# Layer 2's graph messages as three f16 products of high and low halves

## The chip, the cores and the metric
The kernel runs on one core of a Trainium2 chip. The metric is the device time of one execution in microseconds (us), lower is better. Beside it stands a profile of one execution on the same core. Engines: PE is TensorE's matmuls (PEld its weight loads), DVE is VectorE, ACT is ScalarE, POOL is GpSimd, SP is SyncE.

## The reference
A graph block with 6250 nodes of 256 features and 200000 weighted edges sorted by destination. The input is normalised; then a branch of two graph convolutions and a branch of linear attention are added; then a layer of 8 experts is added. The part that the change touches is the sum over edges, done once in each of two layers:

```python
def _gcn_conv(x, edge_index, edge_weight, W, b):
    ...
    norm = dis[row] * ew * dis[col]
    h = x @ W.T
    msg = h[row] * norm[:, None]
    out = jax.ops.segment_sum(msg, col, num_segments=n)
    return out + b

x = _block(x, edge_index, edge_weight, ln6_g, ln6_b, W6, b6)     # layer 1
x = _block(x, edge_index, edge_weight, ln7_g, ln7_b, W7, b7)     # layer 2
return x @ Wp.T + bp
```
The expert layer: `gelu(x W1[e] + b1[e]) W2[e] + b2[e]` for every one of 8 experts, weighted by a mask of the two best. All inputs and outputs are f32.

## The kernel before
Nodes lie in W = 49 windows of 128. Edges lie in 1563 chunks of 128, 32 to a window. Because edges are sorted by destination, nearly all edges of a window's nodes lie in the window's own 32 chunks and 2 more on either side; a window so has 36 *uses* of chunks (29 in the last), and the few edges outside go through a short extra loop (`over`), one round in each layer with this input.

One use is three steps. (1) POOL gathers the 128 source rows of the chunk from a table in HBM into a slot of `gs` (an indirect DMA of 128 KB, L612). (2) DVE makes the chunk's *one-hot* `ss`, 128 edges by 128 nodes, holding an edge's weight in the column of its destination (`scatter_group`, L1274 to L1282, four to a group, U = 4). (3) PE multiplies: `acc` (PSUM bank 0) += ss^T gs, 128 x 256, in f32 (`messages`, L1673 to L1683).

`gs` has 32 slots, so POOL can run up to a window ahead of PE. Before a gather it waits until its slot's last use is done (semaphore `main_used`). `ss` has 18 slots, so DVE runs some groups ahead of PE. PE waits for a group's one-hots (`main_set`) and for each chunk's gather (`main_in`).

Layer 1's window (PE L1742, DVE L1331, ACT L780) weaves the messages with attention, the layer norms and the making of layer 2's table: `next_h` multiplies by W7 into bank 7, ACT's `next_h_scaled` (L764) scales it by `dis` into `u4`, and SP stores `u4` twice, in the table `h2_d` that POOL gathers from in layer 2 and in `self2_d` for the self loops. In layer 1, 3 of 32 chunks a window come from a block gathered ahead (`stash`), so POOL gathers 29. After layer 1, POOL's `gathers(1, ...)` waits until the whole of `h2_d` is stored (semaphore `table`).

Layer 2's window (PE L1839, DVE L1436, ACT L830) has 8 slots. In each, PE does a group of four uses (two groups in the last slot), the first product of one expert (`hidden`, 24 f16 matmuls), and the second product of the expert before (`expert_out`, 12 f16 matmuls). Between the two, ACT does the gelu and a high half, and DVE the low half (`hidden_low`, L1429). The experts already run on *halves*: a value is a high f16 part and the f16 rest, and a product is high x high, high x low and low x high, three f16 matmuls (`HALVES`). Each engine runs its own program in the order written; nothing is scheduled.

Of the kernel before, what the change touches and what calls it, by code (L numbers as in the profile page):

```python
# [24 lines left out]
P = 128  # L25
# [43 lines left out]
Z_UP, W_UP, H_UP = 1024.0, 1024.0, 256.0  # L69
HALVES = ((0, 0), (0, 1), (1, 0))  # L70
# [36 lines left out]
def gps_kernel(nc, x, src_cols, dst_cols, ew_cols, dst_rows, vecs, W6T, W7T, WpT, Wq, Wk, Wv, Wm, W1, W2,  # L107
               ln_cols, mix_cols, Wg, bg, eW, eb1, eb2, out):
    with ExitStack() as ctx:
# [45 lines left out]
        wq = sb("wq", [P, KB, D]); wk = sb("wk", [P, KB, D]); wv = sb("wv", [P, KB, D]); wm = sb("wm", [P, KB, D])  # L155
# [29 lines left out]
        dis = sb("dis", [P, W + 1])  # L185
# [40 lines left out]

        flat_gs = gs[:, :, :].rearrange("p a b -> p (a b)")
# [99 lines left out]
        def _(sp):  # L327
# [110 lines left out]
            def window1(w, first=False, last=False):  # L438
# [22 lines left out]
                sp.dma_start(h2_d[bass.ds(here, P), :], u4[:, :]).then_inc(s["h2_out"], 16)  # L461
# [10 lines left out]
            sp.dma_start(rows(h2_d, W), u4[:, :]).then_inc(s["h2_out"], 16)  # L472
# [150 lines left out]
        def _(act):  # L623
# [268 lines left out]
        def _(dve):  # L892
# [124 lines left out]
            def over_index(turn, n, t):  # L1017
# [3 lines left out]
                def done(i):  # L1021
# [21 lines left out]
                dve.tensor_scalar(so[:, :], iw_o[:, :], dst_f[:, bass.ds(c, 1)], ew[:, bass.ds(c, 1)],  # L1043
                                  ALU.is_equal, ALU.mult).then_inc(links, 1)
# [20 lines left out]
            def over_rows(turn):  # L1065

                n = over_count(dve)
                with dve.Fori(0, n, 1) as t:
                    dve.wait_ge(s["over_used"], turn * n + t + 1)
                    dve.wait_ge(s["over_old"], ((turn - 1) * n + t) * 16 + 16)  # L1070
                    dve.tensor_tensor(over_new[:, :], wide(4), over_old[:, :], ALU.add).then_inc(links, 1)
# [202 lines left out]
            def scatter_group(v, k, at, uses=USES):  # L1274
# [4 lines left out]
                for u in range(k * U, min(k * U + U, uses)):  # L1279
                    c = bass.ds(at + (FRONT + u - SIDE), 1)  # L1280
                    m = dve.tensor_scalar(ss[:, u % S_SLOTS, :], iw[:, :], dst_all[:, c], ew_all[:, c], ALU.is_equal, ALU.mult)  # L1281
# [49 lines left out]
            def window1(w, first=False, last=False):  # L1331
# [56 lines left out]
                scatter_group(v_next, 0, at_next)  # L1388
# [8 lines left out]
            scatter_group(W * USES, 1, 0)  # L1397
            x1_rows(W - 1)
            z1_rows(tc, W - 1)
            scatter_group(W * USES, 2, 0)  # L1400
            scatter_group(W * USES, 3, 0)
# [34 lines left out]
            def window2(w, msgs=True, epilogue=True, last=False):  # L1436
# [5 lines left out]
                for k in range(PIECES if epilogue else NE - LATE):  # L1442
# [8 lines left out]
                    if msgs and k + 4 < GROUPS:  # L1451
                        scatter_group(v, k + 4, at, uses)
# [4 lines left out]
                    if msgs and not last and k == 5:  # L1457
                        dve.wait_ge(s["main_set"], v + USES)
                        set_window(1, w + 1, w + 1)
                        scatter_group(v_next, 0, at_next)  # L1460
                    if msgs and not last and k == 6:
                        scatter_group(v_next, 1, at_next)
                    if msgs and not last and k == 7:
                        scatter_group(v_next, 2, at_next)
# [468 lines left out]
```

## Time and profile before

| | us |
|---|---|
| median of 3 runs (4052.08 to 4053.39) | 4053.29 |
| the profiled execution | 4052.22 |
| its span, first to last instruction | 4050.5 |
| PE busy in the span | 3729.5 (92%) |
| POOL busy | 2997.1 (74%) |
| DVE busy | 2619.1 (65%) |
| ACT busy | 1285.1 (32%) |

The page's share of an engine is a mean over three stages: a preparation to about 222 us, layer 1 to about 2010 us, and layer 2 from the first gather of its table at 2032 us. A line can be a helper's: every f32 or f16 matmul has L1531, and the tile names tell which (`bank<-gs,ss` are the messages, `bank<-experts,w` and `bank<-w,experts` the experts). An f32 matmul shows as two records, a f16 one as one. The idle time before an instruction and what ended it stand in brackets.

### The profile page before, as it was taken

The page shows a single profiled execution, that of the slowest core. Times are in us where ns is not written, and L with a number is a line of the kernel's source. Part 1 is how long each engine was busy: PE and PEld are TensorE (multiplying, and loading weights), DVE is VectorE, ACT ScalarE, POOL GpSimd, SP SyncE. Part 2 cuts the span into 40 slices and gives each one's busy share as a digit, 9 for nine tenths or more (in the row PEclk, how much of TensorE's full clock was granted, in tenths as well). Part 3 has the DMA queues.
Part 4 walks back from the last instruction along what each step waited for, and adds up shares of the span by engine and source line. Part 5 has one row for each costly group of instructions (what it writes and reads, how often), then busy time and mean ns, then how long its engine had stood idle before and what let it go on. Part 6 is the DMA issues. An engine that isn't in the chain of part 4 may idle for free.

```text
span 4050.5 us, 90462 instructions
## 1 busy us (share of the span) xinstructions
PE 3729.5 (92%) x27277; PEld 3101.9 (77%) x27277; DVE 2619.1 (65%) x9622; ACT 1285.1 (32%) x3560; POOL 2997.1 (74%) x3162
## 2 busy tenths in 40 slices
PE   4969888899889989898889999999999999999999
PEld 3747666676667666776678888888888888888887
DVE  7846666666666666666756666666666666666664
ACT  3712222222222222222233333333333333333334
POOL 7767777777777777777677777777777777777773
PEclk9978998988988888988899999999999999999999
DMA  9865554555555544554444444343444444434442
GB/s 313 256 207 154 154 149 145 150 153 148 150 146 153 152 147 144 153 154 146 129 117 119 120 116 119 116 119 115 119 116 119 116 119 116 119 116 119 116 118 63
DMA packets 309764, 567.26 MB, mean 140 GB/s; under 512 B 65193, under 2 KB 208580, under 8 KB 309700
## 3 DMA queue, kind: packets, MB, share of 16 engines
q0 software_dynamic: 150144, 410.19, 35.7%
q1 hardware_dynamic: 159556, 156.37, 11.7%
q8 instruction: 21, 0.34, 0.0%
q14 instruction: 43, 0.35, 0.0%
HBM read 500.30 MB, written 66.00 MB: 140 GB/s over the span
## 4 chain that ended last, share of the span: by engine, by line
PE 69%; DMA 14%; POOL 7%; issue 4%; DVE 3%; SPq 1%; DVEq 1%; ACT 0%; POOLq 0%
PE bank L1531 68%; DMA gs<-h_d,src_row 13%; POOL gs L612 4%; PE bank L1564 2%; DVE ss L1281 1%; SPq L334 1%; POOL t_a L583 0%; POOL t_c L583 0%; POOL u L583 0%; POOL hT L583 0%; SPq L346 0%; DVEq L1281 0%; DVE rstd L870 0%; DVE rstd L872 0%; DVE rstd L871 0%
## 5 line engine op out<-in xcount | busy, mean ns | idle before, releaser
L612 POOL DMA_INDIRECT gs<-h_d,src_row x2979 | 2843.9, 955 | 907.8 <-issue 555.9
L1531 PE MATMUL bank<-gs,ss 128*128 128x256 f32 x7028 | 1875.6, 405 | 207.0 <-DMA gs<-h_d,src_row 156.6
L1531 PEld LDWEIGHTS bank<-gs,ss 128*128 128x128 f32 x7028 | 1283.4, 197 | 602.9 <-DMA gs<-h_d,src_row 319.6
L1281 DVE TENSOR_SCALAR ss<-iw,dst_all,ew_all 128x128 f32<-128x128 f32 x3514 | 978.7, 361 | 73.9 <-PE bank L1531 59.9
L851 ACT ACTIVATE bank<-bank,eb1c 128x128 f32<-128x128 f32 x1616 | 448.9, 341 | 697.1 <-PE bank L1531 682.3
L1531 PE MATMUL bank<-w,experts 128*128 128x128 f16 x9696 | 608.7, 219 | 0.0
L1531 PEld LDWEIGHTS bank<-w,experts 128*128 128x128 f16 x9696 | 572.7, 98 | 40.4 <-issue 16.6
L1531 PE MATMUL bank<-experts,w 128*128 128x256 f16 x4848 | 587.9, 273 | 6.3 <-DVE w L1432 6.3
L1432 DVE SCALAR_TENSOR_TENSOR w<-bank,w 128x512 f16<-128x512 f32 x404 | 278.2, 689 | 483.9 <-ACT w L854 483.9
L1531 PEld LDWEIGHTS bank<-experts,w 128*128 128x128 f16 x4848 | 459.2, 98 | 64.1 <-DVE w L1432 7.7
L1426 DVE SCALAR_TENSOR_TENSOR u<-bank,mask_c,u 128x256 f32<-128x256 f32 x404 | 192.8, 477 | 115.5 <-PE bank L1531 113.6
L854 ACT ACTIVATE w<-bank 128x512 f16<-128x512 f32 x404 | 241.2, 597 | 13.1
L767 ACT ACTIVATE u<-bank,dis 128x256 f32<-128x256 f32 x50 | 23.7, 473 | 546.7 <-PE bank L1531 546.7
L1531 PE MATMUL bank<-w,zT 128*128 128x256 f32 x396 | 139.9, 490 | 0.9 <-ACT zT L736 0.5
L1564 PE MATMUL bank<-ident,u 128*128 128x128 f32 x626 | 113.5, 276 | 19.7 <-DVE u L888 7.0
L1343 DVE TENSOR_SCALAR t_a<-bank 128x256 f32<-128x256 f32 x49 | 20.8, 424 | 170.1 <-PE bank L1531 170.1
L834 ACT COPY xT<-bank 128x256 f32<-128x256 f32 x50 | 18.6, 372 | 342.7 <-PE bank L1564 292.9
L1249 DVE TENSOR_TENSOR prod<-bank,ohhi 128x441 f32<-128x441 f32 x49 | 30.3, 619 | 145.3 <-PE bank L1531 145.3
L761 ACT ACTIVATE gs<-gs,vals 128x255 f32<-128x255 f32 x147 | 77.4, 589 | 135.5 <-DVE vals L1253 135.5
L1531 PEld LDWEIGHTS bank<-w,zT 128*128 128x128 f32 x396 | 100.9, 255 | 22.9 <-ACT zT L726 0.9
L1564 PEld LDWEIGHTS bank<-ident,u 128*128 128x128 f32 x626 | 82.4, 143 | 39.6 <-issue 13.9
L870 DVE TENSOR_TENSOR rstd<-rstd 128x1 f32<-128x1 f32 x591 | 95.1, 161 | 22.9 <-DVE rstd L868 0.3
(318 smaller groups left out, 3366.0 us busy)
## 6 DMA issues: line engine op xcount, KB each, us to landing
gs<-h_d,src_row POOLq DMA_INDIRECT x2979, 2.7
gs<-stash_d SPq DMA_DIRECT2D x49, 384.0 KB, 4.6
hself<-self_d SPq DMA_DIRECT2D x99, 128.0 KB
u<-in_x SPq DMA_DIRECT2D x98, 128.0 KB
slo<-slo_d SPq DMA_DIRECT2D x49, 192.0 KB, 4.1
ew_in<-in_eW SPq DMA_DIRECT2D x49, 168.0 KB, 4.0
out<-u SPq DMA_DIRECT2D x51, 128.0 KB
h_d<-u SPq DMA_DIRECT2D x50, 128.0 KB
```

Of the source, the lines that this page charges most:

```text
L334: sp.dma_start(xh[:, i:i + XG, :], x[i * P:(i + XG) * P, :].rearrange("(t p) d -> p t d", p=P)).then_inc(s["x_first" if i < X_FIRST * XG e ...
L612: pool.indirect_dma_start(gs[:, n, :], None, table[:, :], bass.IndirectOffsetOnAxis(ap=src_row[:, c:c + 1], axis=0), element_offset=P * D) ...
L761: act.activation(row, row, ACT.Identity, scale=vals[:, j, 0:1], bias=vals[:, j, 1:2])
L851: act.activation(hid[e % 2][:, j, :], hid[e % 2][:, j, :], ACT.Gelu, scale=1.0 / (Z_UP * W_UP), bias=eb1c[:, e, j:j + 1]).then_inc(s["act_ ...
L854: act.activation(hT_part[e % 2][0][:, :, :], hid[e % 2], ACT.Copy, scale=H_UP).then_inc(s["h_high"], 1)
L870: ch.link(dve.tensor_tensor(t, y, y, ALU.mult))
L1249: dve.tensor_tensor(prod[:, :, :].rearrange("p (j a) w -> p j a w", j=STASH), found, ohhi[:, :, :].unsqueeze(2).to_broadcast([P, STASH, 3, ...
L1281: m = dve.tensor_scalar(ss[:, u % S_SLOTS, :], iw[:, :], dst_all[:, c], ew_all[:, c], ALU.is_equal, ALU.mult)
L1426: dve.scalar_tensor_tensor(out=u8[:, :], in0=wide((7, 5)[e % 2]), scalar=mask_c[:, e:e + 1], in1=u8[:, :], op0=ALU.mult, op1=ALU.add).then ...
L1432: dve.scalar_tensor_tensor(out=hT_part[e % 2][1][:, :, :], in0=hid[e % 2], scalar=H_UP, in1=hT_part[e % 2][0][:, :, :], op0=ALU.mult, op1= ...
L1531: return pe.matmul(out_ap, lhsT, rhs, start=first, stop=last, **kw)
L1564: m = pe.transpose(half(b)[:, k, :], src[:, k * P:(k + 1) * P], ident[:, :])
```

## The change
Only layer 2's messages change.
- The table `h2_d` stores each row of 256 values as 256 high f16 halves and 256 low ones, in the same 1024 bytes. ACT makes the high half into a new tile `h2_tile` ahead of `u4`, scaled by 1024 more; DVE makes the low half (`h2_low`) once `u4` is written; SP stores `h2_tile` after both.
- Edge weights are split once into high and low f16 halves (`edges_split`), in the room of two weight tiles that are done by then.
- One DVE operation makes both one-hots of a chunk, 2 x 128 f16 in the room of the 128 f32 (`halves=True`), in place of a `tensor_scalar`.
- PE does a use as three f16 matmuls (high x high, high x low, low x high). The first two uses of layer 2's first window, which are empty, are left out (`skip`).
- The scale is taken out in the read of the accumulator (`dis_down`), and in the extra loop.

POOL's program is the same, and a gather moves the same bytes.

```diff
             def next_h_scaled(w):
                 act.wait_ge(s["h7_ps"], w + 1)
                 act.wait_ge(s["h2_out"], 32 * w)
+                act.activation(h2_halves[:, 0, :], wide(7), ACT.Copy, scale=dis_up[:, bass.ds(w, 1)])
                 act.activation(u4[:, :], wide(7), ACT.Copy, scale=dis[:, bass.ds(w, 1)]).then_inc(s["h2_done"], 1)
...
                 sp.wait_ge(s["h2_done"], w + 1)
-                sp.dma_start(h2_d[bass.ds(here, P), :], u4[:, :]).then_inc(s["h2_out"], 16)
+                sp.wait_ge(s["h2_low"], w + 1)
+                sp.dma_start(h2_d[bass.ds(here, P), :], h2_tile[:, :]).then_inc(s["h2_out"], 16)
...
-            def scatter_group(v, k, at, uses=USES):
+            def scatter_group(v, k, at, uses=USES, halves=False):
...
+                    if halves:
+                        m = dve.scalar_tensor_tensor(out=ss_halves[:, u % S_SLOTS, :, :],
+                                                     in0=iw[:, :].unsqueeze(1).to_broadcast([P, 2, P]), scalar=dst_all[:, c],
+                                                     in1=edge_halves[:, :, c].to_broadcast([P, 2, P]),
+                                                     op0=ALU.is_equal, op1=ALU.mult)
+                    else:
+                        m = dve.tensor_scalar(ss[:, u % S_SLOTS, :], iw[:, :], dst_all[:, c], ew_all[:, c], ALU.is_equal,
+                                              ALU.mult)
...
+            def edges_split():
+
+                dve.tensor_scalar(dis_up[:, :], dis[:, :], ROW_UP, None, ALU.mult)
+                dve.tensor_scalar(dis_down[:, :], dis[:, :], 1.0 / (ROW_UP * EDGE_UP), None, ALU.mult)
+                high, low, whole = edge_halves[:, 0, 0:FRONT + NCOL], edge_halves[:, 1, 0:FRONT + NCOL], ew_all[:, 0:FRONT + NCOL]
+                ch.link(dve.tensor_scalar(high, whole, EDGE_UP, None, ALU.mult))
+                ch.link(dve.scalar_tensor_tensor(out=low, in0=whole, scalar=EDGE_UP, in1=high, op0=ALU.mult, op1=ALU.subtract))
+                dve.sem_inc(s["gate"], 1)
+
+            def h2_low(w):
+                dve.wait_ge(s["h2_done"], w + 1)
+                dve.scalar_tensor_tensor(out=h2_halves[:, 1, :], in0=wide(7), scalar=dis_up[:, bass.ds(w, 1)],
+                                         in1=h2_halves[:, 0, :], op0=ALU.mult, op1=ALU.subtract).then_inc(s["h2_low"], 1)
...
             for k in range(4):
                 scatter_group(0, k, 0)
+            edges_split()
             over_rows(1)
...
-                    m = mm(acc, ss[:, u % S_SLOTS, :], gs[:, n, :], u == 0, True, skip_group_check=True)
-                    m.then_inc(s["main_used"], 1 if u + 1 < uses else USES - u)
+                    if layer:
+                        for b, a in HALVES:
+                            m = mm(acc, ss_halves[:, u % S_SLOTS, b, :], gs_halves[:, n, a, :], u == skip and (b, a) == HALVES[0], True,
+                                   skip_group_check=True)
+                    else:
+                        m = mm(acc, ss[:, u % S_SLOTS, :], gs[:, n, :], u == 0, True, skip_group_check=True)
+                    m.then_inc(s["main_used"], (1 if u + 1 < uses else USES - u) + (skip if u == k * U + skip else 0))
...
                 pe.wait_ge(s["yT_set"], m + 1)
                 pe.wait_ge(s["h2_done"], m + 1)
+                pe.wait_ge(s["h2_low"], m + 1)
                 by_rows(7, zT, w6, s["h6_ps"])
```

DVE in the loop of layer 2, the start of a window: a group of one-hots (`ss`), then the low half of an expert's hidden rows (`w`, which is `hT_part`). Before:

```order
L1281 ISA [waits main_used]
L1281 TENSOR_SCALAR ss<-iw,dst_all,ew_all 128x128
L1281 ISA
L1281 TENSOR_SCALAR ss<-iw,dst_all,ew_all 128x128
L1281 ISA
L1281 TENSOR_SCALAR ss<-iw,dst_all,ew_all 128x128
L1281 ISA
L1281 TENSOR_SCALAR ss<-iw,dst_all,ew_all 128x128
L1431 ISA
L1432 SCALAR_TENSOR_TENSOR w<-bank,w 128x512 [waits h_high]
```
The same place after (`wkv` holds the edge halves):

```order
L1301 ISA [waits main_used]
L1301 SCALAR_TENSOR_TENSOR ss<-iw,dst_all,wkv 128x256
L1301 ISA
L1301 SCALAR_TENSOR_TENSOR ss<-iw,dst_all,wkv 128x256
L1301 ISA
L1301 SCALAR_TENSOR_TENSOR ss<-iw,dst_all,wkv 128x256
L1301 ISA
L1301 SCALAR_TENSOR_TENSOR ss<-iw,dst_all,wkv 128x256
L1474 ISA
L1475 SCALAR_TENSOR_TENSOR w<-bank,w 128x512 [waits h_high]
```
Nothing moved; each one-hot is twice as wide and has another form.

DVE at the end of layer 1, between the norm of the last window's rows (`u`) and the norm of its attention rows (`st<-bank`). Before:

```order
L888 TENSOR_SCALAR u<-u,mv,rstd 128x255 [waits dve_links]
L1281 TENSOR_SCALAR ss<-iw,dst_all,ew_all 128x128 [waits main_used]
L1281 TENSOR_SCALAR ss<-iw,dst_all,ew_all 128x128 x3
L1281 TENSOR_SCALAR ss<-iw,dst_all,ew_all 128x128 [waits main_used]
L1281 TENSOR_SCALAR ss<-iw,dst_all,ew_all 128x128 x3
L879 BN_STATS st<-bank 128x6 [waits mn_tp,m_ps]
```
And after (`h_tile` is `h2_tile`):

```order
L900 TENSOR_SCALAR u<-u,mv,rstd 128x255 [waits dve_links]
L1301 SCALAR_TENSOR_TENSOR ss<-iw,dst_all,wkv 128x256 [waits main_used]
L1301 SCALAR_TENSOR_TENSOR ss<-iw,dst_all,wkv 128x256 x3
L1328 SCALAR_TENSOR_TENSOR h_tile<-bank,dis_up,h_tile 128x256 [waits h2_done]
L1301 SCALAR_TENSOR_TENSOR ss<-iw,dst_all,wkv 128x256 [waits main_used]
L1301 SCALAR_TENSOR_TENSOR ss<-iw,dst_all,wkv 128x256 x3
L891 BN_STATS st<-bank 128x6 [waits mn_tp,m_ps]
```
The low half of the last rows of the table stands between two groups of one-hots, and the norm behind it now comes after a wait for ACT. In the other windows of layer 1 the low half stands at the window's end, ahead of the next read of the accumulator.

## Rows read from the trace of the kernel before

**Rows 1.** Busy us by stretch: PE, PEld, DVE, ACT, POOL, then granted clock, DMA, GB/s.
```profile
320.00:1990.00 1670.00, 1489.77 (x6903) 1144.38 (x6904) 1123.42 (x4596) 384.07 (x998) 1267.02 (x1323) 0.89 0.51 149
2100.00:3950.00 1850.00, 1834.79 (x17332) 1625.74 (x17331) 1155.33 (x3836) 691.83 (x2032) 1401.22 (x1474) 1.00 0.41 118
```
**Rows 2.** POOL's waits, 2100 to 3950 us: us in total, times, longest.
```profile
POOL gs L612 <- issue: 287.6, 944, 0.3
POOL gs L612 <- PE bank L1531: 161.5, 530, 0.3
```
**Rows 3.** All of line L612 in layer 2: ns min/median/max, first and last start.
```profile
L612 POOL DMA_INDIRECT gs<-h_d,src_row x1563: 942/947/1077, 2032.5 to 3994.3; - x196
...
DMA to landing us min/median/max: 2.7/2.8/3.1
```
**Rows 4.** Timeline of POOL, the last two gathers: start, us, what, [idle before].
```profile
3993.04 0.94 POOL L612 DMA_INDIRECT gs<-h_d,src_row  x1 [0.30 <-PE bank L1531]
3994.29 0.95 POOL L612 DMA_INDIRECT gs<-h_d,src_row  x1 [0.30 <-issue]
```
**Rows 5.** Timeline of PE in a window of layer 2, and the next window's wait.
```profile
2639.02 0.70 PE L1531 MATMUL bank<-gs,ss 128*128 128x256 f32 x2 [0.46 <-DMA gs<-h_d,src_row]
...
2649.54 1.47 PE L1531 MATMUL bank<-experts,w 128*128 128x256 f16 x12
2650.85 1.89 PE L1531 MATMUL bank<-gs,ss 128*128 128x256 f32 x8
2652.58 1.50 PE L1531 MATMUL bank<-w,experts 128*128 128x128 f16 x24
2653.98 1.48 PE L1531 MATMUL bank<-experts,w 128*128 128x256 f16 x12
...
2679.28 0.70 PE L1531 MATMUL bank<-gs,ss 128*128 128x256 f32 x2 [0.47 <-DMA gs<-h_d,src_row]
```
**Rows 6.** Timeline of DVE in the same window.
```profile
2643.32 0.47 DVE L1426 SCALAR_TENSOR_TENSOR u<-bank,mask_c,u 128x256 f32<-128x256 f32 x1
2643.71 1.11 DVE L1281 TENSOR_SCALAR ss<-iw,dst_all,ew_all 128x128 f32<-128x128 f32 x4
...
2648.14 1.11 DVE L1281 TENSOR_SCALAR ss<-iw,dst_all,ew_all 128x128 f32<-128x128 f32 x4
2649.16 0.42 DVE L1468 TENSOR_TENSOR u<-bank,u 128x256 f32<-128x256 f32 x1
...
2653.17 0.68 DVE L1432 SCALAR_TENSOR_TENSOR w<-bank,w 128x512 f16<-128x512 f32 x1
```
**Rows 7.** Lines L1281 and L1455 in layer 2: ns min/median/max of one.
```profile
L1281 DVE TENSOR_SCALAR ss<-iw,dst_all,ew_all x1664: 327/341/570, 2100.7 to 3949.0; 128x128 f32<-128x128 f32 x185
...
L1455 DVE SCALAR_TENSOR_TENSOR hself<-hself,dis,vec x47: 470/476/480, 2101.7 to 3944.3; 128x256 f32<-128x256 f32 x47
```
**Rows 8.** Timeline around two long gathers of layer 1.
```profile
588.59 0.42 DVE L1385 TENSOR_TENSOR t_c<-u,vec 128x256 f32<-128x256 f32 x1
588.64 1.20 POOL L612 DMA_INDIRECT gs<-h_d,src_row  x1 [0.30 <-PE bank L1531]
...
684.47 0.30 DVE L1241 TENSOR_TENSOR ohhi<-iota_p,shi 128x147 f32<-128x147 f32 x1
...
684.64 1.36 POOL L612 DMA_INDIRECT gs<-h_d,src_row  x1 [0.30 <-issue]
684.69 0.50 DVE L1359 SCALAR_TENSOR_TENSOR experts<-ew_in,experts 128x336 f32 x1
```
**Rows 9.** Timeline between the layers.
```profile
2026.87 0.47 ACT L767 ACTIVATE u<-bank,dis 128x256 f32<-128x256 f32 x1 [2.16 <-PE bank L1531]
...
2031.26 0.94 POOL L597 DMA_INDIRECT go<-h_d,idx_o  x1 [20.49 <-issue]
```
**Rows 10.** Timeline of DVE at the start of layer 1.
```profile
234.96 0.42 DVE L1071 TENSOR_TENSOR over_new<-bank,over_old 128x256 f32<-128x256 f32 x1 [13.76 <-DMA over_old<-self_d]
```
**Rows 11.** Timeline of PE in the last window with messages.
```profile
3995.54 1.89 PE L1531 MATMUL bank<-gs,ss 128*128 128x256 f32 x8
```

More of the change, by code:

```diff
@@ L471, in _ @@
             sp.wait_ge(s["h2_done"], W + 1)
[L472 removed]
+            sp.wait_ge(s["h2_low"], W + 1)
+            sp.dma_start(rows(h2_d, W), h2_tile[:, :]).then_inc(s["h2_out"], 16)
             sp.dma_start(rows(self2_d, W), u4[:, :]).then_inc(s["h2_out"], 16)
@@ L1042, in over_index @@
                 dve.wait_ge(links, done(8))
-                dve.tensor_scalar(so[:, :], iw_o[:, :], dst_f[:, bass.ds(c, 1)], ew[:, bass.ds(c, 1)],
-                                  ALU.is_equal, ALU.mult).then_inc(links, 1)
+                if turn == 2:
+                    dve.scalar_tensor_tensor(out=so_halves, in0=iw_o[:, :].unsqueeze(1).to_broadcast([P, 2, P]),
+                                             scalar=dst_f[:, bass.ds(c, 1)],
+                                             in1=edge_halves[:, :, bass.ds(c + FRONT, 1)].to_broadcast([P, 2, P]),
+                                             op0=ALU.is_equal, op1=ALU.mult).then_inc(links, 1)
+                else:
+                    dve.tensor_scalar(so[:, :], iw_o[:, :], dst_f[:, bass.ds(c, 1)], ew[:, bass.ds(c, 1)],
+                                      ALU.is_equal, ALU.mult).then_inc(links, 1)
                 return w
@@ L1070, in over_rows @@
                     dve.wait_ge(s["over_old"], ((turn - 1) * n + t) * 16 + 16)
-                    dve.tensor_tensor(over_new[:, :], wide(4), over_old[:, :], ALU.add).then_inc(links, 1)
+                    dve.scalar_tensor_tensor(out=over_new[:, :], in0=wide(4), scalar=1.0 / (ROW_UP * EDGE_UP) if turn == 2 else 1.0,
+                                             in1=over_old[:, :], op0=ALU.mult, op1=ALU.add).then_inc(links, 1)
                     over_index(turn, n, t + 1)
@@ L1387, in window1 @@
                 set_window(0, w + 1, w + 1)
-                scatter_group(v_next, 0, at_next)
+                scatter_group(v_next, 0, at_next, halves=last)
+                h2_low(w)
                 assert tc.n == (L1_FIRST if first else L1_LINKS), tc.n
@@ L1451, in window2 @@
                     if msgs and k + 4 < GROUPS:
-                        scatter_group(v, k + 4, at, uses)
+                        scatter_group(v, k + 4, at, uses, halves=True)
                     if msgs and k == 3:
@@ L1500, in window2 @@
                     dve.wait_ge(s["self_set"], W + w + 1)
-                    dve.scalar_tensor_tensor(out=u7[:, :], in0=acc, scalar=dis[:, bass.ds(w + 1, 1)], in1=hself[:, :],
+                    dve.scalar_tensor_tensor(out=u7[:, :], in0=acc, scalar=dis_down[:, bass.ds(w + 1, 1)], in1=hself[:, :],
                                              op0=ALU.mult, op1=ALU.add).then_inc(s["acc_read"], 1)
                     if not last:
-                        scatter_group(v_next, 3, at_next)
+                        scatter_group(v_next, 3, at_next, halves=True)
                     dve.wait_ge(s["acc_read"], W + w + 1)
@@ L1671, in _, with messages @@
             m.then_inc(s["deg_fold"], 1)
-            def messages(layer, w, k, uses=USES):
+            def messages(layer, w, k, uses=USES, skip=0):
                 pe.wait_ge(s["main_set"], (layer * W + w) * USES + (k * U + U))
-                for u in range(k * U, min(k * U + U, uses)):
+                for u in range(k * U + skip, min(k * U + U, uses)):
                     ahead, n = divmod(u - SIDE, CH)
@@ L1807, in _ @@
             n = over(2)
-            messages(1, 0, 0)
+            messages(1, 0, 0, skip=SIDE)
             over_done(2, n)
```

34 lines of the change are left out of this document (24 added, 10 removed).

## The prediction
> **What bounds the kernel now.** I read the busy shares by stretch first, because layer 1 and layer 2 are different programs. In layer 2, the only stretch where the messages change, PE is busy 1834.79 of 1850 us and POOL 1401.22 of 1850 [rows 1]. That looks like a kernel bound by PE, and the change shortens PE's work. So the next view is POOL's waits: before each gather POOL idles, put down to "issue" or to PE, but the longest idle of either kind is 0.3 us [rows 2]. A wait for PE that is never longer than the idle with no wait is no wait. The last gathers show the undisturbed rhythm: starts 1.25 us apart, 0.95 of work and 0.30 of idle [rows 4]. Over all of layer 2, 1563 gathers run from 2032.5 to 3994.3 us [rows 3], which is 1961.8 / 1562 = 1.256 us each. POOL runs back to back from the first gather to the last. PE's view agrees: it waits 0.46 us for a gather at 2639.02 and 0.47 at 2679.28, the same place one window later [rows 5]. The period is 40.26 us, against 32 x 1.25 = 40.0 for a window's 32 gathers, and PE works 39.8 of it. So both are full, but POOL sets the pace and PE follows with 1% to spare. In layer 1 the gathers keep the same pace (the stretch holds 1267.02 us of POOL in 1670, the same 76%) while PE is busy 1489.77 of 1670 [rows 1], with more to spare.
>
> **What is left over in the gather's rhythm.** 1.256 - 1.25 = 0.006 us each, 9.3 us in layer 2. It comes from single longer gathers, up to 1077 ns [rows 3]. Two places of layer 1 show what lengthens them [rows 8]. The gather at 588.64 took 1.20, 0.25 too long; a VectorE operation with both inputs in SBUF (L1385, 128x256) ran from 588.59 to 589.01. 589.01 - 0.25 - 588.64 = 0.12: at 0.12 us after its start the gather needs something that VectorE holds, and gets it when the operation ends. The gather at 684.64 took 1.36, 0.41 too long; L1359, also with two SBUF inputs, ended at 685.19, and 685.19 - 0.41 - 684.64 = 0.14. So a VectorE operation of this kind under way at that instant delays the gather by its remaining time, and on POOL's path a delay is a delay of the kernel.
>
> **The change, part by part.**
> *PE, messages of layer 2.* A use is two f32 passes now: 8 records in 2652.58 - 2650.85 = 1.73 us, 0.432 a use. After, it is three f16 matmuls of 256 columns, which the experts have: 12 in 2650.85 - 2649.54 = 1.31, 0.109 each, 0.328 a use [rows 5]. A window's 36 uses save 3.8 us, and PE falls to 36.0 of 40.3. On the path: nothing, since POOL does not wait for PE. What PE gains it waits for gathers.
> *VectorE, the one-hots: the term that decides.* The four of a group start 0.255 us apart now (2648.14 to 2649.16 is four). The new one is a 128x256 operation with a column scalar and two SBUF inputs, iw and the edge halves. L1455 has this form and takes 476 ns [rows 7]; back to back such records follow 0.39 apart (2643.32 to 2643.71) [rows 6]. VectorE's own work rises by 36 x 0.135 = 4.9 us a window, from 1155.33 / 1850 x 40.26 = 25.1 to 30, hidden under POOL's 40. But each holds what the gather needs. The old hold, worked out from the 9.3 us: 1757 one-hots (48 windows of 36, one of 29) of hold h, met by a need every 1.25 us, delay by 1757 h^2 / (2 x 1.25); h = 0.115 us. The new hold: between 256 elements (0.42 us, L1385) and 336 (0.50, L1359) lie 80 elements and 0.08 us [rows 8], so 256 elements stream for 0.26 us, and 0.25 of L1385 was seen to be held. I take 0.27. Four holds 0.39 apart span 3 x 0.39 + 0.27 = 1.44 us, so about one need falls into each group. Its mean delay is three holds of 0.27^2 / 2 plus the piece of the fourth inside 1.25 us (0.018), over 1.25: 0.102 us. Groups: 48 x 9 + 8 = 440. 440 x 0.102 = 45 us, less the 9.3 that go: +36 us. Bounds: below, the new operation holds nothing, -9 us; above, a group's four holds run together (a rival below), +349. Between them I take the row of the same size, L1385. That gathers and groups meet at random is assumed; if a slot's phase is fixed, each of nine groups costs 0 to 0.27 every window, and their sum strays by some 25 us.
> *Layer 1, every window.* ScalarE gets a second activation (L767 has 0.47) and VectorE one more operation from PSUM (as L1426, 0.47 [rows 6]), on which PE's next sums and SP's store of the table wait. Queued behind it on VectorE: the next window's accumulator read. Layer 1's PE idles 180 of 1670 us, about 4 us in a window of 29 gathers, and POOL runs up to a window ahead; so nothing, or 1 us a window (49 us) if that cover were gone.
> *Splitting the edges, once.* Two passes over 1576 columns, about 3.5 us, lie where VectorE waits 13.76 us for a DMA at 234.96 [rows 10]. They hold the gathers' resource like the one-hots, up to 1.6 us at a stretch: +1.
> *From layer 1 to layer 2.* POOL idles 20.49 us until the table is written; here one activation and one VectorE operation join the chain, behind ScalarE's 0.47 us at 2026.87 [rows 9] and ahead of the store: 0.47 + 0.48, +1. VectorE's later norm starts some 4 us late, but feeds only PE, which is behind POOL here anyway.
> *The end.* The gather before the last starts at 3993.04 [rows 4] and lands 2.8 us later [rows 3], at 3995.8. PE began the last full group at 3995.54 [rows 11] and reached that gather's use at about 3996.8; now it waits there instead and is done about 1 us sooner: -1. If PE enters the tail at a lower granted clock (0.89 in layer 1, where it has pauses, 1.00 in layer 2 [rows 1]), up to 5 us are lost.
> *Sum.* The profiled execution took 4052.22 us, 1.07 below the median of 4053.29, so one stands for the other. 4053 + 36 + 1 + 1 - 1 = 4090; I say 4089.
>
> **Rivals.**
> *No more hold than now.* The in1 of the new operation is one column spread over 128; if that is held no longer than a scalar, or the groups fall between the needs, the time is 4045 (no delays at all) to 4061. For it: most two-input operations miss the instant. Against: L1385 and L1359.
> *The holds run together.* Then a group blocks for 1.44 us, each group delays a gather by 1.44 - 1.25 / 2 = 0.815, and 440 x 0.815 - 9 = +349: 4402. For it: at 684.64 the gather was due as L1241 ended (684.77), L1359 had begun at 684.69, and the gather did not get in between [rows 8]. Against: four one-hots overlap today (341 ns records [rows 7], 0.255 apart) and no gather of layer 2 exceeds 1077 ns. The Trainium skill, page SBUF — State Buffer, section "Who interferes with whom", says that such an operation takes the port pair it shares with GpSimd for its whole instruction and that the other side blocks fully. By that a hold would be 0.476 and a group 1.65 us long, and the time 4495; the 0.42 us record at 588.59 bears out the blocking, and no row yet the whole length.
> *PE is the bound after all.* Then 3.8 us x 48.8 windows come back: 4053 - 185 = 3868. For it: 99% busy. Against: POOL's 0.3 us.
> *VectorE comes late for PE.* In slot 1 its hidden_low ends at 2653.85 and PE's matmul on it starts at 2653.98 [rows 5, 6]: 0.13 to spare. Each group is now 0.54 longer. Eight slots at 0.54 and 1.7 for PE coming earlier in one make 6 us against PE's slack of 5; the 1 us over costs 49: about 4138.
>
> **Chances.** Forecast 0.60, own range 4065 to 4115; no more hold 0.18; holds together 0.12; VectorE late 0.05; PE the bound 0.05. 0.2% is 8 us, about what a measurement can tell from no change: faster is PE's case and the lower end of "no more hold", 0.08; the same 0.17; slower 0.75. The range runs from 4052 to 4125: it leaves out the case of 4402, PE's case and a part of the others.
>
> **What would show it.** Right: gathers of layer 2 at 1.275 to 1.285 us each, many with 0.1 to 0.3 us on top, and their idle still 0.30; messages' uses at 0.33 us and PE about 88% busy, waiting for gathers in most slots; new one-hots of 0.48, 0.39 apart. Wrong: gathers at 1.256 or less (no hold), many above 1.5 (holds together), POOL idle over 0.3 before a gather (PE or VectorE late), or a window shorter than 40 us.

## The result, and the profile after

| | before | after |
|---|---|---|
| median, us | 4052.68 (4 runs, 4051.5 to 4053.39) | 4139.99 (4 runs, 4136.61 to 4145.67) |
| ratio | | 1.0217, 95% interval 1.0205 to 1.0229 |
| profiled execution, its span, us | 4052.22, 4050.5 | 4140.12, 4138.4 |
| last gather of layer 1 to the first of layer 2's table, us (starts) | 22.7 | 24.8 |
| first to last gather of layer 2, us (starts) | 1961.8 | 2049.7 |
| last gather to the end of the span, us | 56.2 | 58.0 |

The kernel is 87 us slower where 36 were forecast. The stretch of layer 2's gathers grew by 87.9 us, and the rest cancels: 2.1 between the layers and 1.8 at the end against 3.4 that the first gather came earlier and 0.6 in layer 1.

The first view is the one that named the bound, PE and POOL by stretch (columns as in [rows 1]: PE, PEld, DVE, ACT, POOL, granted clock, DMA share, GB/s), the second POOL's waits over 2100 to 4050 us as in [rows 2].
```profile
2100.00:3950.00 1850.00, 1658.38 (x18157) 1429.58 (x18155) 1313.15 (x3664) 661.77 (x1944) 1420.73 (x1410) 0.98 0.39 112
```
```profile
POOL gs L623 <- issue: 326.0, 1070, 0.3
POOL gs L623 <- PE bank L1574: 126.7, 416, 0.3
```
PE fell from 1834.79 to 1658.38 us of 1850, 90%. POOL is busier with fewer gathers: 1410 in place of 1474. And it still never idles for more than 0.3 us before one. So POOL is still the bound, nobody keeps it waiting, and each gather takes longer. All of layer 2's gathers in one row say how much (busy us, mean ns, then the idle time before them), for the kernel before and the one after:
```profile
L612 POOL DMA_INDIRECT gs<-h_d,src_row x1563 | 1486.9, 951 | 476.2 <-issue 306.2 <-PE bank L1531 170.0
```
```profile
L623 POOL DMA_INDIRECT gs<-h_d,src_row x1563 | 1574.8, 1008 | 476.2 <-issue 343.1 <-PE bank L1574 133.1
```
The idle time is the same to the tenth, 476.2 us. The busy time rose by 87.9 us, which is the whole growth of layer 2. The row that answers to [rows 3] shows the kind of growth: the median is as before, the longest went from 1077 ns to 1809.
```profile
L623 POOL DMA_INDIRECT gs<-h_d,src_row x1563: 942/946/1809, 2030.7 to 4080.3; - x196
```
The timeline of DVE and POOL shows single cases (start, us, engine, line). First, one that is not delayed and one that is:
```profile
3962.15 1.72 DVE L1301 SCALAR_TENSOR_TENSOR ss<-iw,dst_all,wkv 128x256 f16<-128x256 f32 x4 [0.97 <-PE bank L1574]
3962.22 0.94 POOL L623 DMA_INDIRECT gs<-h_d,src_row  x1 [0.30 <-PE bank L1574]
...
2673.56 1.66 DVE L1301 SCALAR_TENSOR_TENSOR ss<-iw,dst_all,wkv 128x256 f16<-128x256 f32 x4
2673.65 1.20 POOL L623 DMA_INDIRECT gs<-h_d,src_row  x1 [0.30 <-issue]
```
Call the moment at which a gather wants the resource that it shares with DVE its *need*, and the time in which a DVE operation keeps it a *hold*. The prediction read the need at 0.12 and 0.14 us after a gather's start; 0.125 fits the rows below. At 3962.35 the group's first one-hot had run for 0.20 us, and the gather passed. At 2673.78 it had run for 0.22, and the gather was held for 0.25, to 2674.03, where that one-hot ends (2673.56 + 0.48). So a one-hot holds from some 0.2 us after its start to its end, about 0.27 of 0.48 us, as forecast. Over all of layer 2 the beginning of the hold is not sharp. Of the needs that fell into one one-hot's record alone, none of the 81 less than 0.14 us after its start was held, all 224 from 0.22 us on were, and between the two 56 of 103. Two cases are not like the first two:
```profile
2669.61 1.67 DVE L1301 SCALAR_TENSOR_TENSOR ss<-iw,dst_all,wkv 128x256 f16<-128x256 f32 x4
2670.54 1.55 POOL L623 DMA_INDIRECT gs<-h_d,src_row  x1 [0.30 <-issue]
```
```profile
2640.94 1.66 DVE L1301 SCALAR_TENSOR_TENSOR ss<-iw,dst_all,wkv 128x256 f16<-128x256 f32 x4
2641.15 1.08 POOL L623 DMA_INDIRECT gs<-h_d,src_row  x1 [0.30 <-PE bank L1574]
2642.52 0.48 DVE L1498 SCALAR_TENSOR_TENSOR hself<-hself,dis,vec 128x256 f32<-128x256 f32 x1
2642.54 1.28 POOL L623 DMA_INDIRECT gs<-h_d,src_row  x1 [0.30 <-issue]
```
At 2670.54 the need came in the third one-hot (2670.40 to 2670.88) and was met at the end of the fourth, 0.60 late: two holds ran together. At 2642.54 the group was over, but `hself`'s operation, which also reads two SBUF tiles, followed at once and held the gather for 0.33. It is no chance meeting: the gather before, at 2641.15, was held by the group's first one-hot and let go at its end, 0.48 after the group's start. From there the next need follows in 0.95 + 0.30 = 1.25 us, at 1.73, and `hself`'s operation runs from 1.58 to 2.06. The same pair stands one window later at 2682.92 and 2684.24.

The delays of all 1563 gathers can be put down in this way. A gather's record less 0.947 is its delay, and in layer 2 start + 0.125 + delay falls within 0.03 us on the end of a DVE operation in nearly every case. Counted from 0.03 us each:

| released at the end of | times | us |
|---|---|---|
| the one-hot in progress | 288 | 51.7 |
| the one-hot after it (two holds together) | 34 | 20.9 |
| `hself`'s operation, L1498 | 47 | 17.7 |
| other operations | 41 | 6.0 |
| all, after | 410 | 96.3 |
| all, before | 102 | 7.6 |

### The profile page after: what moved, and what is told of

It reads as the page before. It is cut to its first block, busy times and chain, and to the rows that moved or that the text cites. A ratio compares the mean times of both kernels' runs of the same rounds, so it can differ in the third digit from the quotient of the medians.

```text
span 4138.4 us, 94265 instructions
## 1 busy us (share of the span) xinstructions
PE 3601.2 (87%) x29029; PEld 2952.0 (71%) x29029; DVE 2875.7 (69%) x9676; ACT 1303.3 (31%) x3610; POOL 3084.4 (75%) x3162
## 4 chain that ended last, share of the span: by engine, by line
PE 53%; DMA 18%; DVE 10%; POOL 7%; issue 7%; ACT 2%; DVEq 1%; SPq 1%; POOLq 0%; ACTq 0%
PE bank L1574 51%; DMA gs<-h_d,src_row 17%; POOL gs L623 7%; PE bank L1607 2%; DVE ss L1301 2%; ACT bank L863 1%; DVE ss L1306 1%; DVE w L1475 1%; DVE rstd L882 1%; DVE rstd L883 1%; DVE rstd L884 1%; ACT w L866 1%; DVE st L891 1%; DVEq L1301 1%; SPq L343 0%
## 5 line engine op out<-in xcount | busy, mean ns | idle before, releaser
L623 POOL DMA_INDIRECT gs<-h_d,src_row x2979 | 2931.3, 984 | 907.7 <-issue 583.6
L1574 PE MATMUL bank<-gs,ss 128*128 128x256 f16 (+1 forms) x8779 | 1699.3, 333 | 345.9 <-DMA gs<-h_d,src_row 297.0
L1574 PEld LDWEIGHTS bank<-gs,ss 128*128 128x128 f16 (+1 forms) x8779 | 1128.3, 139 | 766.2 <-DMA gs<-h_d,src_row 496.7
L1301 DVE SCALAR_TENSOR_TENSOR ss<-iw,dst_all,wkv 128x256 f16<-128x256 f32 x1757 | 732.2, 479 | 54.0 <-PE bank L1574 46.8
L1574 PE MATMUL bank<-experts,w 128*128 128x256 f16 x4848 | 622.5, 283 | 70.2 <-DVE w L1475 70.2
L1574 PEld LDWEIGHTS bank<-experts,w 128*128 128x128 f16 x4848 | 477.8, 102 | 146.3 <-issue 69.0
L1306 DVE TENSOR_SCALAR ss<-iw,dst_all,ew_all 128x128 f32<-128x128 f32 x1757 | 487.9, 363 | 7.2 <-DVE iw L1312 5.6
L866 ACT ACTIVATE w<-bank 128x512 f16<-128x512 f32 x404 | 241.2, 597 | 12.8
L778 ACT ACTIVATE h_tile<-bank,dis_up 128x256 f16<-128x256 f32 x50 | 23.7, 474 | 539.3 <-PE bank L1574 539.3
L1328 DVE SCALAR_TENSOR_TENSOR h_tile<-bank,dis_up,h_tile 128x256 f16<-128x256 f32 x50 | 24.2, 484 | 239.1 <-ACT u L779 239.1
```

The lines of the kernel that those rows point to most:

```text
L623: pool.indirect_dma_start(gs[:, n, :], None, table[:, :], bass.IndirectOffsetOnAxis(ap=src_row[:, c:c + 1], axis=0), element_offset=P * D) ...
L866: act.activation(hT_part[e % 2][0][:, :, :], hid[e % 2], ACT.Copy, scale=H_UP).then_inc(s["h_high"], 1)
L1301: m = dve.scalar_tensor_tensor(out=ss_halves[:, u % S_SLOTS, :, :], in0=iw[:, :].unsqueeze(1).to_broadcast([P, 2, P]), scalar=dst_all[:, c ...
L1574: return pe.matmul(out_ap, lhsT, rhs, start=first, stop=last, **kw)
```

## The experiments
The theory: all of the +87 us are holds of DVE operations with two SBUF inputs, above all the new one-hots, on something that the gathers need. Rival 1: the faster f16 products move the order of work, and that delays the gathers. Rival 2: the additions at the end of layer 1 and between the layers cost it. The chips used give the kernel before 4051.9, 4061.3 and 4053.8 us, so ratios to it on the same chip are compared. The diffs are shortened: `slot` stands for `u % S_SLOTS`, `dst` for `dst_all[:, c]`, and lines that only move other things out of the way are left out. The row of layer 2's gathers is shown for each; the idle time in it is 476.1 to 476.5 us in every one, so the busy time tells all of layer 2.

### Two one-input operations per use
```diff
-m = dve.scalar_tensor_tensor(out=ss_halves[:, slot], in0=iw, scalar=dst, in1=edge_halves[:, :, c], ...)
+dve.tensor_scalar(ss_halves[:, slot, 0, :], iw, dst, ew_all[:, c], ALU.is_equal, ALU.mult)
+m = dve.tensor_scalar(ss_halves[:, slot, 1, :], iw, dst, edge_low[:, c], ALU.is_equal, ALU.mult)
```


> Each one-hot half of layer 2 is made by its own tensor_scalar (f16 out, one SBUF input, f32 columns for the weight's high and low part; the edge weight is not scaled up), products on PE as in the changed kernel. Theory (the two-input operation's hold on what the gather needs is the whole cost): 72 short holds of about 0.115 us a window in place of 36, so layer 2's delays go from 96 us to 10-20, total 4050 to 4070. Rival 1 (the faster f16 products shift the order of work and that delays the gathers): stays near 4140. Rival 2 (the additions at the end of layer 1 and between the layers cost it): stays near 4140.

Measured: 4094.17 us, ratio 1.0099 (1.0083 to 1.0116).
```profile
L623 POOL DMA_INDIRECT gs<-h_d,src_row x1563 | 1535.0, 982 | 476.4 <-issue 334.6 <-PE bank L1577 141.7
```
Half of the cost is gone, but not all: 52 us of delays, not 10 to 20. The one-hots have 5.4 of them. 45 lie at operations that the kernel before has too, as here:
```profile
2635.13 0.34 DVE L1303 TENSOR_SCALAR ss<-iw,dst_all,wkv 128x128 f16<-128x128 f32 x1
2635.30 1.71 POOL L623 DMA_INDIRECT gs<-h_d,src_row  x1 [0.30 <-issue]
2635.39 0.48 DVE L1501 SCALAR_TENSOR_TENSOR hself<-hself,dis,vec 128x256 f32<-128x256 f32 x1
2635.78 0.41 DVE L1491 SCALAR_TENSOR_TENSOR w<-zT,w 128x256 f16<-128x256 f32 x1
```
The need at 2635.42 falls into the last one-hot and is met at 2636.19, when two operations with two SBUF inputs behind it are done. That happens in 40 of the windows, 0.76 us each time. The kernel before has the same operations, but there they met no need. So the theory's size is wrong as soon as a group's length changes: who is hit is a matter of phase, and a phase repeats in every window.

### As many operations as before, one input
```diff
-m = dve.scalar_tensor_tensor(out=ss_halves[:, slot], in0=iw, scalar=dst, in1=edge_halves[:, :, c], ...)
+m = dve.tensor_scalar(ss_halves[:, slot, 0, :], iw, dst, ew_all[:, c], ALU.is_equal, ALU.mult)
...
-    m = mm(acc, ss_halves[:, slot, b, :], gs_halves[:, n, a, :], ...)
+    m = mm(acc, ss_halves[:, slot, 0, :], gs_halves[:, n, a, :], ...)
```


> One tensor_scalar per use, as many as in the kernel before, writes the f16 high half of the weight only; PE still does three f16 products, the third with the high half again; this leaves out the low half of the edge weights in layer 2. Everything else as in the changed kernel. Theory: the holds of the kernel before, so its delays (8 us in layer 2) and 4050 to 4060. Rivals 1 and 2: near 4140.

Measured: 4047.95 us, ratio 0.9988 (0.9979 to 0.9998).
```profile
L623 POOL DMA_INDIRECT gs<-h_d,src_row x1563 | 1483.0, 949 | 476.1 <-issue 343.0 <-PE bank L1572 133.1
```
With three f16 products a use, the table in halves and all additions of layer 1, but without the low half of the edge weights in the products, the cost is gone. Rivals 1 and 2 fall: what costs is how the one-hots are made. This run changes their form and their width together.

### PE at its old pace
```diff
-for b, a in HALVES:
+for b, a in HALVES + ((1, 1),):
     m = mm(acc, ss_halves[:, u % S_SLOTS, b, :], gs_halves[:, n, a, :], ...)
```


> The changed kernel with a fourth f16 product (low by low) in layer 2's main messages, so that a use costs PE 0.44 us, the pace of the two f32 passes before; the one-hots stay the new ones. Theory: delays of the gathers as in the changed kernel, 4140 with some 25 us either way because the phases of groups against gathers shift. Rival 1 (PE's new pace is the cause): back to 4053. A third case: PE, at 40 of 41.8 us a window, becomes the bound in some windows, 4150 to 4170.

Measured: 4152.17 us, ratio 1.0249 (1.0232 to 1.0266).
```profile
L623 POOL DMA_INDIRECT gs<-h_d,src_row x1563 | 1587.6, 1016 | 476.1 <-issue 344.9 <-PE bank L1574 131.3
```
The cost stays with PE at the pace of the f32 messages, and is 12.8 us higher than in the changed kernel: 48 gathers held through two one-hots in place of 34. PE did not become the bound, since POOL's idle time is the same. Rival 1 falls a second time.

### The same operation with its node numbers in PSUM
```diff
+iw_ps, logits, mask_ps = bank[3][:, 0:P], bank[4][:, D:D + NE], bank[4][0:NE, ...]
-dve.tensor_scalar(iw[:, :], iota_p, win_first, None, ALU.add)
+dve.tensor_scalar(iw_ps if layer else iw[:, :], iota_p, win_first, None, ALU.add)
-m = dve.scalar_tensor_tensor(out=ss_halves[:, slot], in0=iw, ...)
+m = dve.scalar_tensor_tensor(out=ss_halves[:, slot], in0=iw_ps, ...)
```


> The changed kernel with the window's node numbers kept in a PSUM bank in layer 2, so that the same one-hot operation (same shape, same output) reads only one input from SBUF; logits and the mask's transpose move to another bank to free it. Theory (only operations with both inputs in SBUF hold what the gather needs): the one-hots' 73 us of delays vanish and with them the runs into the next operation; what is left in layer 2 is 5 to 20 us: 4045 to 4065. If the operation's form or length counts and not where its inputs lie: near 4140. Rivals 1 and 2: near 4140.

Measured: 4052.77 us, ratio 1.0002 (0.9992 to 1.0011).
```profile
L625 POOL DMA_INDIRECT gs<-h_d,src_row x1563 | 1488.6, 952 | 476.1 <-issue 318.6 <-PE bank L1577 157.5
```
```profile
L1303 DVE SCALAR_TENSOR_TENSOR ss<-bank,dst_all,wkv x1614: 466/474/486, 2099.6 to 3895.0; 128x256 f16<-128x256 f32 x180
```
The operation is as long as in the changed kernel (474 ns against 480), of the same shape and output, and not one delay of a gather ends with it. So what costs is neither the length nor the count of these operations, but that both their inputs come from SBUF. Of the 10.7 us of delays that are left, 9.4 are at `hself`'s operation.

### Half as long, twice as many
```diff
-m = dve.scalar_tensor_tensor(out=ss_halves[:, slot], ...)          # 128x256
+for h in range(2):
+    m = dve.scalar_tensor_tensor(out=ss_halves[:, slot, h, :], ...)    # 128x128
```


> The changed kernel with each one-hot made by two operations of 128x128 with two SBUF inputs (high half, low half) in place of one of 128x256. Theory (each such operation holds about as long as its elements stream, 0.27 us for 256, so 0.14 for 128, with a gap behind it): a need that meets a group is held half as long, so the one-hots' own 73 us of delays fall to 25 to 40 and single excesses of one-hots stay under 0.2 us; total 4075 to 4110, with some 30 us either way for operations once a window that the new phases bring onto a need. Rival (holds that follow each other closely run together): a group of eight blocks for about 2 us, delays above 1 us, total over 4200.

Measured: 4258.52 us, ratio 1.0482 (1.0466 to 1.0498).
```profile
L623 POOL DMA_INDIRECT gs<-h_d,src_row x1563 | 1689.3, 1081 | 476.4 <-issue 380.7 <-PE bank L1574 95.7
```
```profile
2635.36 2.18 DVE L1302 SCALAR_TENSOR_TENSOR ss<-iw,dst_all,wkv 128x128 f16<-128x128 f32 x8
2636.04 3.06 POOL L623 DMA_INDIRECT gs<-h_d,src_row  x1 [0.30 <-issue]
2637.46 0.48 DVE L1498 SCALAR_TENSOR_TENSOR hself<-hself,dis,vec 128x256 f32<-128x256 f32 x1
2637.85 0.42 DVE L1488 SCALAR_TENSOR_TENSOR w<-zT,w 128x256 f16<-128x256 f32 x1
```
The rival was right. This gather needs at 2636.16, in the third of eight one-hots, and gets in at 2638.27, when the five behind it, `hself`'s operation and one more are done: 2.11 us. 48 gathers were held like that for 101 us in all, and 48 more to the end of their group for 59. Each kind lies in one of a window's nine groups, the same one every time. In most of the others the same operations, as close, let a gather in at the end of the first, after at most 0.19 us (0.33 with the operations of 128x256). A single hold is about half as long, as forecast, and it doesn't help where holds run together.

### A gap behind every one-hot
```diff
 m = dve.scalar_tensor_tensor(out=ss_halves[:, slot], in0=iw, ...)
+m = dve.tensor_copy(h2_tile[:, 14 * slot:14 * slot + 14], bank[3][:, 0:14])
```


> The changed kernel with a small copy out of PSUM (128x14) behind every one-hot of layer 2, which widens the gap between two holds; the bank that it reads is freed as in the run with the node numbers in PSUM, and the one-hots still read both inputs from SBUF. Theory (a hold runs into the next only because the gap behind it is under 0.1 us): no gather is held through two operations any more, none longer than about 0.35 us over its 0.95; the 24 us of such runs and part of the 18 us at hself's operation go: 4095 to 4125. If runs through two operations have another cause: still some 40 gathers with 0.6 or more on top, near 4140.

Measured: 4145.18 us, ratio 1.0209 (1.0194 to 1.0225).
```profile
L626 POOL DMA_INDIRECT gs<-h_d,src_row x1563: 942/947/1373, 2030.7 to 4079.9; - x196
```
```profile
2600.35 1.16 POOL L626 DMA_INDIRECT gs<-h_d,src_row  x1 [0.30 <-issue]
2600.69 0.47 DVE L1304 SCALAR_TENSOR_TENSOR ss<-iw,dst_all,wkv 128x256 f16<-128x256 f32 x1
2601.09 0.16 DVE L1309 COPY h_tile<-bank 128x14 f32<-128x14 f32 x1
...
2601.64 0.47 DVE L1304 SCALAR_TENSOR_TENSOR ss<-iw,dst_all,wkv 128x256 f16<-128x256 f32 x1
2601.82 1.12 POOL L626 DMA_INDIRECT gs<-h_d,src_row  x1 [0.30 <-issue]
```
The mechanism was right and its price was not. No gather is held through two one-hots any more; the longest fell from 1809 to 1373 ns. But the sum of delays is 94.6 us (96.3 before the edit), since more gathers are hit, 536 by one-hots in place of 322. The rows show why: one-hots now start 0.475 us apart (at 2600.69, and two further at 2601.64). A gather that was let go at the end of one has its next need 1.25 us later, and 3 x 0.475 = 1.43 after that end another one-hot ends, so the need falls 0.18 ahead of it and is held again: 1.12 in place of 0.95. 284 of the 536 gathers stand in runs of four in a row; in the changed kernel no run is longer than two.

### The other three operations as well
```diff
+vec_ps, u7_ps = bank[3][:, P:P + D], bank[1][:, D:2 * D]
-scalar_tensor_tensor(out=hself, in0=hself, scalar=dis, in1=vec[:, 1, :])
+scalar_tensor_tensor(out=hself, in0=hself, scalar=dis, in1=vec_ps)
-scalar_tensor_tensor(out=u7, in0=acc, scalar=dis_down, in1=hself)
+scalar_tensor_tensor(out=u7_ps, in0=acc, scalar=dis_down, in1=hself)
-scalar_tensor_tensor(out=u3, in0=u7, scalar=0.0, in1=u1)
+scalar_tensor_tensor(out=u3, in0=u7_ps, scalar=0.0, in1=u1)
-scalar_tensor_tensor(out=nT_part[1], in0=zT, scalar=Z_UP, in1=nT_part[0])
+scalar_tensor_tensor(out=nT_part[1], in0=half(1), scalar=Z_UP, in1=nT_part[0])
```


> The changed kernel with the node numbers in PSUM (as in the earlier run, 4052.8) and the other three operations of layer 2 that read two SBUF tiles of 256 columns turned into ones that read one: the bias row for hself is kept in PSUM, the accumulated row goes to PSUM before it is added, and the low half of the normed rows is taken from PSUM. Theory: layer 2's gathers lose their last 11 us of delays, under 2 us stay: 4038 to 4046, faster than the kernel before. If these operations were only marks of the phase and others take their place: 4050 to 4055.

Measured: 4052.30 us beside 4061.34 for the kernel before on this chip, ratio 0.9978 (0.9969 to 0.9987).
```profile
L626 POOL DMA_INDIRECT gs<-h_d,src_row x1563 | 1482.4, 948 | 476.5 <-issue 322.8 <-PE bank L1579 153.7
```
2 gathers of 1563 are delayed by more than 0.03 us, 0.2 us in all. This version beats both kernels, by 0.2% of the one before and by some 2.3% of the changed one (0.9978 / 1.0217). Measured by the ratio it is in the expected range (0.9978 x 4052.7 = 4044). But of the 9 us to the kernel before, the traces place only 4.1 in layer 2, where first to last gather takes 1957.7 us in place of 1961.8. Where the rest lies is not shown: the kernel before has no trace on this chip, and the start of the first gather alone lies between 218.4 and 223.8 us in the traces of this case.

### The same moves without the change
The edit moves the node numbers into PSUM and changes the three operations, as in the run above, but in the kernel before:
```diff
-m = dve.tensor_scalar(ss[:, u % S_SLOTS, :], iw[:, :], dst_all[:, c], ew_all[:, c], ALU.is_equal, ALU.mult)
+m = dve.tensor_scalar(ss[:, u % S_SLOTS, :], iw_ps, dst_all[:, c], ew_all[:, c], ALU.is_equal, ALU.mult)
```


> The kernel before (f32 messages, tensor_scalar one-hots) with the same moves into PSUM and nothing of the change. Theory: its 7.6 us of delays in layer 2 go, but PE works 39.8 us of a window that POOL could then do in 40.0, so 4044 to 4050; if it ends level with the run of the changed kernel with one input, the f16 products bring nothing here even without their cost; if it stays at 4052, PE's pace has become the bound and the f16 products are worth the difference.

Measured: 4053.42 us, ratio 0.9980 (0.9971 to 0.9989), on the same chip.
```profile
L615 POOL DMA_INDIRECT gs<-h_d,src_row x1563 | 1482.0, 948 | 476.4 <-issue 311.5 <-PE bank L1536 164.9
```
Level with the run before it, with f32 messages and `tensor_scalar` one-hots. POOL's idle time didn't grow, so PE at its old pace doesn't become the bound even when no gather is delayed. The f16 products bring nothing that can be measured here, also without their cost.

### The two-operation version again, with the three moves
The edit is the first experiment's, and the diff of the three operations shown above on top of it.

> The run with two tensor_scalar one-hots per use (1.0099 of the kernel before, 52 us of delays in layer 2, 45 of them at two operations that were there before: the low half of the normed rows and the add of the accumulated row), with those two and hself's operation reading one SBUF input, as in the run with one input. Theory (its delays were not the one-hots' but those of other two-input operations which the longer groups had brought onto a need): layer 2's delays fall from 52 to 6 to 12 us, ratio 0.998 to 1.003. If the longer groups themselves are what costs: it stays near 1.01.

Measured: 4059.76 us beside 4053.83, ratio 1.0016 (1.0006 to 1.0025).
```profile
L626 POOL DMA_INDIRECT gs<-h_d,src_row x1563 | 1491.0, 954 | 476.1 <-issue 326.8 <-PE bank L1581 149.3
```
As the theory has it: the sum of delays fell from 52 to 11 us. The first experiment's miss was the other operations.

### The three moves, with the one-hots in SBUF
The edit is the diff of the three operations alone, in the changed kernel.

> The changed kernel, its one-hots still with two SBUF inputs, but with the other three operations of layer 2 reading one SBUF input. Theory: the 19 us of delays at hself's operation and the accumulated row's go, the one-hots keep 73 with some 25 either way as the phases shift: ratio 1.012 to 1.024 (1.0217 without the edit). If the delays put down to those operations were the groups' own: 1.02 or more and the same sum of delays, 96 us.

Measured: 4134.78 us beside 4053.83, ratio 1.0198 (1.0181 to 1.0215).
```profile
L626 POOL DMA_INDIRECT gs<-h_d,src_row x1563 | 1568.7, 1004 | 476.1 <-issue 341.2 <-PE bank L1578 135.0
```
`hself`'s delays are gone, and yet the sum falls by 6.6 us alone, to 89.7. The one-hots have some 85 of it now, 39 of 1563 gathers held through two of them (34 in the changed kernel) and 3 through three. A delay that is taken away moves all needs behind it, and some of them onto a one-hot. So the shares of the table above don't add up like parts: without the one-hots' two inputs 10.7 us are left, without the others' 89.7, without both 0.2.

## Why the prediction was right and where it was wrong
- *What bounds the kernel.* Right. POOL's idle time in layer 2 is 476.2 us before and after, and PE's 176 us went into waits: 120.5 us for gathers in 2100 to 3950 (15.2 in the kernel before), 57.1 for DVE's `hidden_low`.
- *PE's saving is worth nothing.* Right, and shown from both sides: PE at its old pace brings 12.8 us more of delays and no wait of POOL, and without any delays the kernel takes the same with f32 messages as with f16 ones. The messages run as forecast: 12 matmuls in 1.31 us.
```profile
2681.20 1.47 PE L1574 MATMUL bank<-gs,ss 128*128 128x256 f16 x12
2682.51 0.38 PE L1607 MATMUL bank<-ident,u 128*128 128x128 f32 x2
...
2694.35 1.22 PE L1574 MATMUL bank<-gs,ss 128*128 128x256 f16 x9
2696.29 0.50 PE L1574 MATMUL bank<-gs,ss 128*128 128x256 f16 x3 [0.73 <-DMA gs<-h_d,src_row]
```
- *What is held, when, and for how long.* Right: the need 0.12 us after a gather's start, a hold of about 0.27 us at the end of a one-hot, records of 0.48 us 0.39 apart:
```profile
L1301 DVE SCALAR_TENSOR_TENSOR ss<-iw,dst_all,wkv x1589: 466/480/549, 2099.6 to 3948.8; 128x256 f16<-128x256 f32 x199
```
  On this the Trainium skill, page SBUF — State Buffer, section "Who interferes with whom", says that a DVE instruction with two SBUF inputs contends with a GpSimd instruction that reads SBUF, as its second input comes through the read interface that the two share. The runs bear that out: 72.6 us of delays at one-hots with the node numbers in SBUF, none at a one-hot with them in PSUM. The same page of the Trainium skill, section "Summary: rules for kernel authors", has for two SBUF inputs that the second to issue fully blocks until the first finishes. The trace agrees on the end, at which held gathers are let go, but not on the beginning: none of 81 needs in the first 0.14 us of a one-hot was held, and the gather at 3962.22 passes 0.20 us into an operation of 0.48.
- *The step that failed: 0.102 us of delay per group, 440 x 0.102 = 45 us.* In its place the trace has 96.3 / 440 = 0.219. It consists of three parts. Needs that were held to the end of the one-hot in progress make 51.7 / 440 = 0.118, near the 0.102. That nearness is in part luck, as the sum took chance meetings: in the versions with four products, with the three moves alone and with gaps the same part is 0.129, 0.138 and 0.191. 20.9 / 440 = 0.048 come from holds that run together. That rival was priced as all or nothing, +349 or none; it happened in 34 cases, and its evidence, the gather at 684.64 of [rows 8], was set aside because the old one-hots show no such case, though they have one SBUF input. The last 23.7 / 440 = 0.054 come at other operations, above all `hself`'s, which follows a group at once. The sum counted the new operations alone, and not what a shifted need meets next.
- *"That gathers and groups meet at random is assumed", with some 25 us of stray.* They don't meet at random. Versions with the same hold per one-hot gave 89.7, 94.6, 96.3 and 108.6 us of delays, 19 apart and so within the stray, but all of them at about twice the forecast 45. What the stray did not foresee are the other operations: with `tensor_scalar` twice as often there were 52 us, of which 45 at two operations that met a need in most windows.
- *The 9.3 us that go.* By the same counting 7.6. Nearly all were holds of the one-input one-hots, 0.13 us at most, and these are gone with them: 0.2 are left in the run with one input, and as little in the kernel before when its `tensor_scalar` takes the node numbers from PSUM. So one SBUF input doesn't make an operation free: the f32 `tensor_scalar` out of SBUF held gathers, if briefly.
- *Layer 1.* Right: 1787.4 us from its first gather to its last before, 1786.8 after.
- *Splitting the edges.* +1 forecast. Two gathers are longer, by 0.37 and 1.28 us; what held the first is not shown. The second shows the hold on a long operation: needed at 222.08, met at 223.37, where the operation ends.
```profile
220.34 1.32 POOL L623 DMA_INDIRECT gs<-h_d,src_row  x1 [0.30 <-issue]
...
221.57 1.80 DVE L1323 SCALAR_TENSOR_TENSOR wkv<-ew_all,wkv 128x1576 f16<-128x1576 f32 x1
221.96 2.23 POOL L623 DMA_INDIRECT gs<-h_d,src_row  x1 [0.30 <-issue]
```
- *Between the layers.* +1 forecast, +2.1 measured; POOL idles 22.58 us where it idled 20.49 [rows 9]. From ACT's activation (2024.09, in [rows 9] 2026.87) to the gather it is 5.33 us in place of 4.39, the +0.94 of the working. The other 1.1 lie ahead of it, at a wait that the sum does not hold. DVE's read of the accumulator, `t_b`, stands behind a group of the new one-hots and the low half, and PE, which did not wait there before, now does:
```profile
2013.67 0.48 DVE L1343 SCALAR_TENSOR_TENSOR t_b<-bank,dis,hself 128x256 f32<-128x256 f32 x1
...
2014.21 0.44 PE L1607 MATMUL bank<-ident,t_b 128*128 128x128 f32 x2 [0.91 <-DVE t_b L1343]
```
  The read starts 7.77 us after layer 1's last gather in place of 6.14. Of these 1.63 us, 0.94 are the wider group and the low half; why DVE comes to that group 0.69 later stays open. PE could make up for 0.55.
- *The end.* -1 forecast, +1.8 measured. PE was indeed done sooner, but by 0.27 and not by 1: the first matmuls behind the last full group (`bank<-eb2r,maskT`) start 2.81 us after the last gather's start, and 3.08 before. Then DVE's low half came later (a wait of 2.40 us against 1.72), and the clock dropped behind that wait, a loss that was named but not put into the sum: the matmuls from 4101.34 to 4108.86 take 7.52 us where they took 5.91. The stretch (columns as above; the granted clock is the third number from the end) lies between the two levels of 1.2 and 2.4 GHz; in the kernel before the answering stretch has 1.00.
```profile
4085.00:4100.00 15.00, 12.72 (x159) 11.32 (x156) 6.97 (x24) 8.23 (x25) 0.00 (x0) 1.00 0.09 27
4100.00:4108.00 8.00, 6.66 (x63) 6.30 (x64) 3.11 (x8) 3.07 (x9) 0.00 (x0) 0.79 0.01 2
```
- *VectorE comes late for PE.* It happened, and cost nothing. PE waits for `hidden_low` in slot 2 of most windows, as here, behind the longer groups. The rival priced it against PE's slack of 5 us a window; PE now idles 192 of 1850 us, and POOL never had to wait. That this rival's 4138 lies near the measured 4140 is chance.
```profile
2638.18 1.48 PE L1574 MATMUL bank<-experts,w 128*128 128x256 f16 x12 [1.34 <-DVE w L1475]
```

What stays open: why a need between 0.14 and 0.22 us into a one-hot is held in some cases and not in others, and why a waiting gather gets in at the first release in most groups and loses several in a row in others, with operations as close together. The spacing decides it in part, since a wider gap ended it between one-hots; in the run with halves as separate operations it was fixed by the group's place in the window.

## What to carry to other kernels
Where POOL's indirect gathers are the bound, count the DVE operations with both inputs in SBUF, not DVE's busy time: move one input to PSUM, and the same operation costs the gathers nothing (the 128x256 one-hot did not). A saving on an engine that follows the bound is worth nothing, and what it is paid with can be paid by the bound. And where two loops run locked to each other, don't price their collisions as chance: a hit repeats in every window, and removing or widening one operation moves the hits to others.

## What the runs showed of the hardware that was not expected
- Holds of operations with two SBUF inputs run together over up to eight operations: a gather of 0.95 us took 3.06. Operations half as long made it worse, 207 us of delays in layer 2 in place of 96.
- A delayed gather keeps its delay in step: with one-hots 0.475 us apart and gathers 1.25, 71 times four gathers in a row were held.
- The 128x256 operation takes 474 ns with an input in PSUM and 480 with both in SBUF: the move makes this operation no longer.
